# Transposing transfers in place of TensorE transposes and PSUM copies in the attention part of an attention and FP4 feed-forward kernel

## What was changed

The transposes of the quantised tiles, and those of normalised x from the second sweep on, are done by `dma_start_transpose` on SyncE's queue, from SBUF to SBUF. The jobs QT, and NT from sweep 1 on, with their copies by VectorE, are gone; `stg` grows to hold a whole tile of 11 blocks; `xnlT` is laid out by token tile, so the projections read it with a strided operand. `make_plan` assumes 6 us for a transpose of a quantised tile and 7 us for one of x, and places the transfers in the queue accordingly.

```diff
-            xnlT = sba("xnlT", [128, NCC, 512], BF16)
+            xnlT = sba("xnlT", [128, 4, NCC, 128], BF16)
-            stg = sba("stg", [128, 2, 8, 128], BF16)
+            stg = sba("stg", [128, 2, 11, 128], BF16)
...
+            def transpose_x(t):
+                sp.wait_ge(ap_ve, t + 1)
+                if t % 4 == 0:
+                    sp.wait_ge(bg_pe, job_of[("QP", t // 4 - 1, 7)] + 1)
+                sp.dma_start_transpose(out=xnlT[:, t % 4, :, :],
+                                       in_=xnl_t[:, t % 2, :]).then_inc(d_xnT[t % 2], 16)
...
+            def transpose_q(c):
+                nch = call_len(calls[c]) // 128
+                sp.wait_ge(q_ve, c + 1)
+                if c >= 2:
+                    sp.wait_ge(o_q[c % 2], 16 * (c // 2))
+                sp.dma_start_transpose(out=stg[:, c % 2, 0:nch, :],
+                                       in_=qo[:, c % 2, 0:128 * nch]).then_inc(d_tr[c % 2], 16)
...
-                sp.wait_ge(bg_ve, n + 1)
-                sp.dma_start(out=dst, in_=stg[:, m % 2, 0:nch, :]).then_inc(o_q[m % 2], 16)
+                sp.wait_ge(d_tr[c % 2], 16 * (c // 2 + 1))
+                sp.dma_start(out=dst, in_=stg[:, c % 2, 0:nch, :]).then_inc(o_q[c % 2], 16)
...
-                elif kind == "QT":
-                    c, g = job[1], job[2]
-                    m = qjobs[n]
-                    nch = call_chunks(calls[c], g)[1]
-                    if m >= 2:
-                        ve.wait_ge(o_q[m % 2], 16 * (m // 2))
-                    ve.tensor_copy(stg[:, m % 2, 0:nch, :], tr[:, 0:nch, :]).then_inc(bg_ve, 1)
...
-                return [(w_qkT[:, cc, sl(d)], xnlT[:, cc, :]) for cc in range(2 * p, 2 * p + 2)]
+                return [(w_qkT[:, cc, sl(d)], xnlT[:, :, cc, :]) for cc in range(2 * p, 2 * p + 2)]
...
-                if job[0] in ("K", "QP"):
-                    pe.wait_ge(bg_ve, job_of[("NT", 4 * job[1] + 3)] + 1)
+                if job[0] in ("K", "V", "QP"):
+                    if job[1] == 0:
+                        pe.wait_ge(bg_ve, job_of[("NT", 3)] + 1)
+                    else:
+                        for i in range(2):
+                            pe.wait_ge(d_xnT[i], 16 * 2 * job[1])
```

In the plan:

```diff
+            spev.append((t + .9, ("xT", nap)))
+            done[("xT", nap)] = t + 7.
...
-                done[("q", qc)] = t + d + .1
-                qts.append(("QT", qc, 0))
-                if c[0] == "d":
-                    qts.append(("QT", qc, 1))
+                tt = max(t + d + .1, done.get(("sto", qc - 2), 0.))
+                spev.append((tt, ("tr", qc)))
+                done[("tr", qc)] = tt + 6.
+                spev.append((tt + 6., ("qs", qc)))
+                done[("sto", qc)] = tt + 10.
```

More of the change, by code:

```diff
@@ L50 @@
 PIECES = {"NT": 2, "WQ": 2, "WO": 2, "K": 4, "QP": 4, "V": 2, "G1": 3, "G2": 1, "G3": 1,
-          "OP": 4, "QT": 2}
+          "OP": 4}
 PECOST = {"NT": .27, "WQ": .27, "WO": .27, "K": .43, "QP": .43, "V": .6, "G1": .6,
-          "G2": .15, "G3": .15, "OP": .43, "QT": .27}
+          "G2": .15, "G3": .15, "OP": .43}
 EVCOST = {"NT": .8, "WQ": .8, "WO": .8, "K": 1.3, "QP": 1.3, "V": .5, "G1": .9, "G2": .6,
-          "G3": .7, "OP": .8, "QT": .8}
+          "G3": .7, "OP": .8}
 def make_plan(NT):
@@ L71, in make_plan @@
     job_of = {}
-    qjobs = {}
     def add_job(j):
@@ L76, in add_job @@
         job_of[j] = len(jobs) - 1
-        if j[0] == "QT":
-            qjobs[len(jobs) - 1] = len(qjobs)
         return len(jobs) - 1
     def set_jobs(s):
-        js = [("NT", 4 * s + i) for i in range(4)] + [("K", s), ("V", s)]
+        js = [("NT", i) for i in range(4)] if s == 0 else []
+        js += [("K", s), ("V", s)]
         js += [("QP", s, d) for d in range(8)] + [("G1", s), ("G2", s), ("G3", s)]
@@ L127, in make_plan @@
     for t in range(4):
-        done[("ap", t)] = done[("A", t)] = 0.
+        done[("ap", t)] = done[("A", t)] = done[("xT", t)] = 0.
     for n in range(len(jobs)):
@@ L142, in make_plan @@
     n_gu = 2 + 2 * NJT
-    n_q = n_gu + 2 * 2 * NCC
     spev = []
@@ L147, in make_plan @@
     wo = [("WO", i) for i in range(9, 17)]
-    qts = []
     cur = None
@@ L172, in ready @@
         t -= .15
-        if j[0] == "NT":
-            return at("ap", j[1]) <= t
         if j[0] in ("K", "V", "QP"):
@@ L177, in ready @@
                 return False
-            return job_at("ev", "NT", 4 * j[1] + 3) <= t
+            return at("xT", 4 * j[1] + 3) <= t
         if j[0] == "G1":
@@ L184, in ready @@
             return at("wo", j[1]) <= t
-        if j[0] == "OP":
-            return at("norm", 8 * (j[1] // 4) + 7) <= t and job_at("ev", "WO", 16) <= t
-        return at("q", j[1]) <= t
+        return at("norm", 8 * (j[1] // 4) + 7) <= t and job_at("ev", "WO", 16) <= t
     def begin(job):
@@ L191, in begin @@
         if not cur:
-            for lst in (qts, urgent, ops, wo):
+            for lst in (urgent, ops, wo):
                 if lst and lst[0] == job:
@@ L326, in ve_next @@
             j = jobs[nev]
-            if not (j[0] == "QT" and qjobs[nev] >= 2 and at("sto", qjobs[nev] - 2) > t) and \
-                    not (j[0] == "OP" and no2 < j[1] - 1):
+            if j[0] != "OP" or no2 >= j[1] - 1:
                 ve.append(("ev", nev))
@@ L331, in ve_next @@
                 done[("ev", nev)] = t + d + .1
-                if j[0] == "QT":
-                    spev.append((t + d, ("qs", nev)))
-                    done[("sto", qjobs[nev])] = t + d + 4.
                 nev += 1
@@ L341, in ve_next @@
             return .2
-        if nap < NT and at("A", nap) <= t and job_at("pe", "NT", nap - 2) <= t:
+        if nap < NT and at("A", nap) <= t and at("xT", nap - 2) <= t and \
+                (nap % 4 > 0 or job_at("pe", "QP", nap // 4 - 1, 7) <= t):
             ve.append(("ap", nap))
             done[("ap", nap)] = t + 1.
+            spev.append((t + .9, ("xT", nap)))
+            done[("xT", nap)] = t + 7.
             if nap + 2 < NT:
@@ L372, in ve_next @@
                 return None
-            if qi == NQOPS - 1 and (job_at("pe", "QT", qc - 2, 0) > t if qc >= 2 else
+            if qi == NQOPS - 1 and (at("tr", qc - 2) > t if qc >= 2 else
                                     job_at("pe", "WO", 16) > t):
-                return None
-            if qi == NQOPS - 1 and qc >= 2 and calls[qc - 2][0] == "d" and \
-                    job_at("pe", "QT", qc - 2, 1) > t:
                 return None
@@ L408, in make_plan @@
             tve += ve_next(t) or .05
-        if pv == NE and no2 == NT and qc == len(calls) and nev == len(jobs) and not qts \
+        if pv == NE and no2 == NT and qc == len(calls) and nev == len(jobs) \
                 and not ops and not cur:
@@ L415, in make_plan @@
         spev.append((t_gu + 12. * i, ("wg", i)))
-        spev.append((at("sto", n_q - 1) + 12. * i, ("wu", i)))
+        spev.append((at("sto", len(calls) - 1) + 12. * i, ("wu", i)))
     sp += [it[1] for it in sorted(spev, key=lambda q: q[0])]
     return dict(steps=steps, NE=NE, calls=calls, pe=pe, ve=ve, ac=ac, sp=sp, jobs=jobs,
-                job_of=job_of, qjobs=qjobs)
+                job_of=job_of)
 def build_nc(T):
@@ L427, in build_nc @@
     steps, NE, calls, jobs = plan["steps"], plan["NE"], plan["calls"], plan["jobs"]
-    job_of, qjobs = plan["job_of"], plan["qjobs"]
-    job_of_qs = {v: n for n, v in qjobs.items()}
+    job_of = plan["job_of"]
     def din(name, shape):
@@ L579, in build_nc @@
         d_q = [sem("d_q0"), sem("d_q1")]
+        d_tr = [sem("d_tr0"), sem("d_tr1")]
+        d_xnT = [sem("d_xnT0"), sem("d_xnT1")]
         d_xqF = [sem("d_xqF0"), sem("d_xqF1")]
@@ L658, in call_len @@
             return JH if c[0] == "d" else 1024
[L660 to L664, removed]
         units = [(0, 4), (4, 4), (8, 3), (11, 4), (15, 4), (19, 3)]
@@ L728, in load_q, with store_q @@
                                  in_=base[sl(kind[1]), :]).then_inc(d_q[c % 2], 16)
[L730 to L733, removed]
+            def transpose_q(c):
[5 more added lines that the diff above has]
+                                       in_=qo[:, c % 2, 0:128 * nch]).then_inc(d_tr[c % 2], 16)
+            def store_q(c):
+                kind = calls[c]
+                nch = call_len(kind) // 128
                 if kind[0] == "d":
-                    dst = wqdT_s[:, kind[1], 11 * kind[2] + c0:11 * kind[2] + c0 + nch, :]
+                    dst = wqdT_s[:, kind[1], sl(kind[2], 11), :]
                 elif kind[0] == "x":
@@ L756, in load_gu @@
                     sp.wait_ge(bg_ve, job_of[("G3", NS - 1)] + 1)
[L757 to L760, removed]
+                    n = 2 + 2 * NJT if name == "wg" else len(calls)
                     for b in range(2):
@@ L806, in _ @@
                     load_q(it[1])
+                elif it[0] == "xT":
+                    transpose_x(it[1])
+                elif it[0] == "tr":
+                    transpose_q(it[1])
                 elif it[0] == "qs":
```

(21 more changed lines are left out.)

## The computation

```python
xn = layernorm(x)                                   # x: (8, 4096, 1024)
# attention: 16 heads of 64, causal, one shared k and one shared v
xa = layernorm(xn, ln_g, ln_b)
q, (k, v) = xa @ w_q.T, split(xa @ w_kv.T)
a = softmax(causal(q * scale**1.5 @ (k * scale**.5).T)) @ v
s = layernorm(merge_heads(a) @ w_out.T, lno_g, lno_b)
# feed-forward, both operands of every product quantised to FP4 in blocks of 16
gate = fp4(xn) @ fp4(w_gate).T                      # w_gate, w_up: (2816, 1024)
h = silu(gate) * (fp4(xn) @ fp4(w_up).T)
g = silu(fp4(h) @ fp4(w_down).T)                    # w_down: (1024, 2816)
out = x + s * g
```

## The kernel as it stood

| | |
|---|---|
| median of three runs | 2592.61 us |
| profiled execution, its own time | 2598.65 us |
| its span on the slowest core | 2597.1 us (all cores 2585.8 to 2597.1) |
| PE busy | 2335.0 us, 90% of the span |
| DVE busy | 2099.3 us, 81% |
| ACT busy | 1657.3 us, 64% |
| attention part | about 0 to 1440 us |

### Profiler output for the unedited kernel

One profiled execution on the slowest core, in us unless ns is written; L12 is line 12 of the kernel. 1 busy time (PEld: TensorE's weight loads), 2 busy tenths in 40 slices (PEclk: granted clock), 3 DMA queues, 4 the chain that ended last, 5 costly groups with the idle time before them and its releaser, 6 DMA issues.

```text
span 2597.1 us, 42274 instructions; the slowest of 8 cores (2585.8 to 2597.1 us)
## 1 busy us (share of the span) xinstructions
PE 2335.0 (90%) x13128; PEld 985.7 (38%) x13128; DVE 2099.3 (81%) x2492; ACT 1657.3 (64%) x1956; POOL 4.2 (0%) x20
## 2 busy tenths in 40 slices
PE   3789999999999999899998689999999999999997
PEld 2333333333333333333222244444444444444443
DVE  6688989899999999899301589888888889888885
ACT  0446789898988999899999144444434444444442
POOL 0000000000000000000000000000000000000000
PEclk9889999999999999999999799999999999999998
DMA  7433232333322323442310412221111222211211
GB/s 185 106 75 77 66 77 81 79 87 82 86 74 74 82 76 75 109 139 73 89 38 9 125 43 57 58 57 48 49 55 49 58 57 57 57 51 43 57 41 49
DMA packets 99444, 185.23 MB, mean 71 GB/s; under 512 B 44192, under 2 KB 48288, under 8 KB 98080
## 3 DMA queue, kind: packets, MB, share of 16 engines
q1 hardware_dynamic: 98784, 182.50, 26.1%
q10 hardware_dynamic: 448, 0.03, 0.0%
HBM read 138.97 MB, written 43.25 MB: 70 GB/s over the span
## 4 chain that ended last, share of the span: by engine, by line
PE 36%; DVE 33%; issue 15%; DMA 8%; ACT 6%; DVEq 1%; SPq 1%; POOL 0%; ACTq 0%; POOLq 0%
PE ps_o L1526 6%; PE ps_o L1470 5%; PE ps_o L1528 4%; DVE hu L1177 4%; DVE hg L1175 4%; PE ps_a L1509 3%; DMA rb<-rr_s 3%; PE ps_b L1509 3%; ACT expb L1307 3%; PE ps_b L1557 3%; DMA rr_s<-rr 3%; PE ps_b L1560 3%; PE ps_a L1560 2%; PE ps_a L1557 2%; DVE hq L1202 2%
## 5 line engine op out<-in xcount | busy, mean ns | idle before, releaser
L1307 ACT ACTIVATE expb<-ps_a,nbias 128x1024 bf16<-128x1024 f32 x576 | 620.3, 1077 | 91.3 <-PE ps_o L1528 34.0
L1307 ACT ACTIVATE expb<-ps_b,nbias 128x1024 bf16<-128x1024 f32 (+1 forms) x576 | 592.9, 1029 | 57.2 <-PE ps_b L1509 21.8
L1526 PE MATMUL ps_o<-expb,VhX 128*128 128x512 bf16 (+3 forms) x1152 | 430.2, 374 | 22.6 <-DVE U L1028 19.8
L1528 PE MATMUL ps_o<-expb,VhX 128*128 128x512 bf16 (+3 forms) x1152 | 420.1, 367 | 0.0
L1594 PE MATMUL ps_o<-wd_sb,hqT 128*128 128x512 bf16 x1408 | 311.0, 381 | 1.6 <-ACT hqT L1356 1.6
L1557 PE MATMUL ps_b<-wg_sb,xqF 128*128 128x512 bf16 (+1 forms) x768 | 295.4, 385 | 0.2 <-ACT hu L1348 0.2
L1560 PE MATMUL ps_b<-wu_sb,xqF 128*128 128x512 bf16 (+1 forms) x768 | 292.6, 381 | 0.0
L1557 PE MATMUL ps_a<-wg_sb,xqF 128*128 128x512 bf16 (+1 forms) x768 | 279.8, 365 | 6.5 <-ACT hu L1348 6.5
L1560 PE MATMUL ps_a<-wu_sb,xqF 128*128 128x512 bf16 (+1 forms) x768 | 279.6, 364 | 0.0
L1509 PE MATMUL ps_a<-QT,KT 64*128 64x512 bf16 (+1 forms) x1152 | 220.8, 378 | 18.7 <-ACT expb L1307 11.5
L1509 PE MATMUL ps_b<-QT,KT 64*128 64x512 bf16 (+2 forms) x1152 | 213.7, 366 | 11.8 <-ACT expb L1307 5.9
(11 more groups left out here) (134 smaller groups left out, 3381.8 us busy)
## 6 DMA issues: line engine op xcount, KB each, us to landing
x_t<-L_attn_x SPq DMA_DIRECT2D x32, 512.0 KB, 5.1
rb<-rr_s SPq DMA_DIRECT2D x128, 128.0 KB, 4.0
xr<-L_attn_x SPq DMA_DIRECT2D x32, 512.0 KB, 6.0
out<-g_sb SPq DMA_DIRECT2D x32, 512.0 KB, 3.8
xv<-L_attn_x SPq DMA_DIRECT2D x30, 512.0 KB, 3.7
qv<-L_ffn_w_gate SPq DMA_DIRECT2D x22, 512.0 KB, 4.1
qv<-L_ffn_w_up SPq DMA_DIRECT2D x22, 512.0 KB, 4.2
qv<-L_ffn_w_down SPq DMA_DIRECT2D x16, 704.0 KB, 4.6
```

The costliest lines, as they stand in the source:

```text
L1307: ac.activation(expb[:, e % NB, :, j0:512], simp[:, :, j0:512], AF.Exp, bias=nbias[:, s % 2, w:w + 1]).then_inc(ex_ac, 1)
L1526: pe.matmul(ao0[:, j0:512], VhX[:, k, 0:128], expb[:, e % NB, 0, j0:512], start=(k == 0), stop=(k == kvmax - 1), skip_group_check=True)
L1528: pe.matmul(ao1[:, j0:512], VhX[:, k, 64:192], expb[:, e % NB, 1, j0:512], start=(k == 0), stop=(k == kvmax - 1), skip_group_check=True).t ...
```

## On the chip

The edit cost 2.7% of the run time.

The changed kernel takes 2659.28 us (median of four runs, 2658.75 to 2736.75) against 2591.74 us before: ratio 1.0268, 95% interval [1.0244, 1.0292]. It is slower by 2.7%, some 68 us. The upper end of each range is a disturbed execution, which the ratios leave out.

The account below looks back on a forecast made before the run. The prediction took TensorE to bound the attention part while background jobs run, with VectorE near full and ScalarE as the cap. 72 us removed minus about 44 for the transfers gave 28 us less, 2565 us, range 2515 to 2650.

Parts of the forecast that it names:

- Nearly all of the 72 us of TensorE lies on the path: Attention part, 65 to 1250 us: removed transposes, 21.9 us of x and 50 of quantised tiles, would nearly all shorten the kernel.
- ScalarE as the cap: Attention, 300 to 650 us: ScalarE at its 96.5% lets 350 us shrink to 321, by 8%; the gain needs only 6%.
- somewhat over half of the gain: SyncE's queue in the attention part: 90 added transposing transfers would cost about 44 of the 72 us gained.
- late sums of the softmax: Attention part: reciprocal sums share SyncE's queue with the transfers; VectorE, in fixed order, stands still if they are late.
- the sum: Whole kernel: 72 us gained on TensorE minus about 44 for the transfers gives 28 us less, 2565 us.
- takes 10 us or more: Attention part: so slow a transfer holds up the sums in every pair of heads, VectorE and TensorE stall; about 2690 us.

## Looking back

### Why the prediction was wrong

**The main cause.** The kernel became slower first of all because the loads of x now come late to engines that work in a fixed order, by lists made from assumed durations. With normalised x transposed by a transfer, the load of the next tile but one stands behind that transfer in SyncE's queue: it is issued 2.4 us after its slot is free instead of 0.1, and lands 8.8 us after instead of 5.0, while the lists were made for about 4. VectorE then stands for the load (51.7 us against 11.1), ScalarE for the statistics (57.5 against 9.0), and TensorE for the copies and exponentials behind them (90 against 27). Three runs bear on it; a point is a hundredth of the time before, about 26 us, and the loss is 2.7 points. With no transfer changed, and only the assumed landing of x set from 5 to 9 us after the start of the apply, the ratio to the kernel before was 1.0152 instead of 1.0268, and the two waits for x were 0.3 and 9.7 us: being told of the late load is worth 1.2 points by itself. With the lists unchanged and only the load issued ahead of the transposing transfer, it landed 7.3 us after and the ratio was 1.0208. With x put back on TensorE, and the quantised tiles still transposed by transfers, the waits were 13.2 and 14.5 us and the ratio 1.0075: all that was done to x is 1.9 of the 2.7 points. What the rest of x's part is made of (the sums waited for in its place, the added transfers, lists that merely come out otherwise) was not taken apart.

**"Nearly all of the 72 us of TensorE lies on the path."** This is the step that failed first. It read a busy share of 97% as work that cannot be moved. With the quantised tiles' 50 us of TensorE and 46 us of VectorE left out, no transfer for them at all, and the quantisation begun no earlier than in the kernel before, the kernel took 2587.34 us, ratio 0.9966: 9 us. With all 72 us gone, the lists of the changed kernel kept, and next to nothing in place of the transposes (the tiles stored as they are, 4 KB copied of each tile of x), it took 2632.11 us, ratio 1.0148: slower still. And in the changed kernel TensorE's busy time fell by 8.4 us where 72 us of records were taken out. The records tell where the 72 us went. About half was overlap: the transposes that are gone covered only some 36 us that no neighbouring record covered as well. The records of all other work then cover 27 us more than before (2282.5 to 2309.8). A part of that can be seen: matmuls after a long stop took 0.59 to 0.63 us instead of 0.38, where the granted clock was 0.53, and over 300 to 650 us the granted clock went from 0.99 to 0.96. Where the freed time of VectorE went can be read on the page: the quantisation ran ahead into it and ended at 1213 us instead of 1249, and VectorE then stood idle in the last sweep.

**ScalarE as the cap, which "leaves room".** The prediction let the stretch shrink until ScalarE was at its 96.5%. The room was not used: ScalarE's busy time in 300 to 650 us went from 309.8 down to 284.9 us. The cap by one engine says nothing of three engines whose lists wait on one another.

**The cost of the transfers, "somewhat over half of the gain", by late sums of the softmax.** The queue was rightly named as the danger, but the wrong transfer on it. From the copy of the accumulator to the normalisation the chain of sums grew from 16.8 to 18.6 us in the mean of the first 56 pairs of heads, and VectorE's wait for them from 26.5 to 33.9 us. The loads of x, which the prediction used only to price a transfer, were what engines waited for; their lateness stood in the sum at nothing, which is the second step that failed: it is worth 1.2 points, some 30 us. With all 90 transfers left out and the same lists the ratio was 1.0148 instead of 1.0268, so the transfers cost 1.2 points, some 31 us; the sum had 44.

**A transposing transfer that "takes 10 us or more" as the way to slower.** They took 5.5 and 4.0 us in the median and 8.6 at most, and the kernel was slower all the same. Its stop of VectorE and TensorE was there, but behind the loads of x. The time of a transfer was the wrong question; its place ahead of another one was the right one.

**The range and the chances.** 2515 to 2650 us did not hold 2659, and slower by over 2% had 0.25. The range rested on a gain of 72 us that was not there. With the 9 us of the tiles in its place (x's share was not priced alone), the same cost of 44 us gives about 2628 us, slower but still inside the range; for the 31 us from there to 2659 the sum had no term, since it put the late loads and the new lists at nothing.

**What stays open.** The quantised tiles alone were slower by 0.75 points, and level (1.0007) when the quantisation began no earlier than in the kernel before. That a denser list of VectorE is the cause fits, but the same pace on the whole change, with the landing of x set to 9 us, made VectorE less busy and gained 0.4 points, with overlapping intervals, and the runs with and without the pace were measured on different chips, each against the kernel before. No run shows how much the time moves when the lists come out otherwise for a reason that has nothing to do with late loads. The feed-forward part, which isn't changed, took about 7 us longer after the last exponential (1170.5 to 1177.9 us on the slowest cores; 1167 to 1172 and 1172 to 1179 over all eight); no run isolates that.

### What to carry to other kernels

Before work is moved to a DMA queue, look at what else is on that queue right behind it: here loads with no slack slipped by 4 us and stopped the engines that had their result next in a fixed list. Where lists are made from assumed durations, take those from the trace of the changed kernel and make them anew; one number, 5 set to 9, gave back 1.2 of 2.7 points here. And price a removal by leaving the work out, not by its busy time: 50 us of TensorE and 46 us of VectorE, on engines 97% and 91% busy in 300 to 650 us, were worth 9 us. The Trainium skill, DMA: Bandwidth & Descriptors, section Rules for kernel authors, says to issue a transfer early and to wait on its semaphore late. The runs agree: with the wait put where the load lands, at 9 us instead of 5, the ratio fell from 1.0268 to 1.0152.

### What the runs showed of the hardware

A transposing transfer holds the issuing queue longer than a plain one: 1.2 us in the median for a tile of 8 blocks of 128x128 and 1.4 for one of 11, against 0.5 us for a plain copy of either. It lands about as soon: 5.5 us against 4.9 in the median for the quantised tiles. It occupies the DMA engines more: 0.49 of 300 to 650 us against 0.37 with plain copies and 0.32 before, and the packets under 512 bytes number 145120 against 45376 with plain copies and 44192 before. The Trainium skill, Advanced Engine Details and Errata, section X-Bar Transpose (TRN2), calls transposing DMAs as fast as regular ones; for the landing the trace agrees within 0.6 us, for the queue and the engines' share it does not.

```profile
L730 SPq DMA_TRANSPOSE stg<-qo x62: 1215/1227/4605, 165.5 to 1212.9; - x62
```

This is the line of the transposing transfers of the quantised tiles in the changed kernel: time on the queue in ns, least, median and most. The plain copies in their place have 470/505/516.
